# A two-layer attention and mixture-of-experts kernel: the first shared expert is laid among the steps of its attention

## The chip, the core and the metric

One program on one core of a Trainium2 chip. It is measured in microseconds (us) of device time for one execution, from the program's start to its end, as the median of several runs. TensorE is the matrix engine, VectorE, ScalarE and GpSimd the engines for everything elementwise, SyncE issues most transfers (DMAs). In profile lines they are PE (PEld for its weight loads), DVE, ACT, POOL and SP; a q behind a name is the engine's own instruction queue, which issues DMAs.

## What is computed

2048 tokens of 256 numbers, fp32, two layers. Each layer adds an attention and a mixture of experts (MoE), both computed from the same normalised input:

```python
xn = _layernorm(x)
x = x + _L0_attn_ref(xn, ...) + _L0_ffn_ref(xn, ...)     # linear attention, elu + 1, 16 heads, 4 batches of 512 tokens
xn = _layernorm(x)                                       # 32 experts, 8 per token, F = 176, and one shared expert
x = x + _L1_attn_ref(xn, ...) + _L1_ffn_ref(xn, ...)     # gated recurrence over 16 chunks; 8 experts, 2 per token

# routing of layer 0
scores = jax.nn.sigmoid(x @ router_weight.T)             # [tokens, 32]; then 4 of 8 groups, then 8 experts
# one expert
h = jax.nn.silu(x @ wg.T) * (x @ wu.T);  acc + cw[:, None] * (h @ wd.T)
# shared expert, SI = 352
shared = jax.nn.silu(x @ sWg.T) * (x @ sWu.T) @ sWd.T
# attention of layer 0
out = QKV / (QK_sum[..., None] + 1e-08);  return out @ wo.T + bo
```

## The kernel before, in words

The tokens are 16 tiles of 128 (NT = 16), four to a chunk of 512 (NBLK = 4). Each engine has a program of its own, in an order written by hand, with semaphores between them; an engine does its instructions in that order alone.

**Head.** Each chunk is loaded, its mean and variance are taken on VectorE (`norm_stats`, `norm_scale`, result `nmr` L1349), ScalarE applies them (`norm_apply` L1117), TensorE turns the result to have width on partitions (`to_width` L689), ScalarE copies it out (`width_out`). GpSimd adds the attention's output bias `bo` to the tokens in `acc` (L618). `logits0` (L698) makes the router's logits for 8 tiles at a time in one PSUM bank, ScalarE takes their sigmoid (`scores` L1128), VectorE picks the experts (`route0`, six pieces a half), counts them (`count_up` L1405). Then TensorE's eight query products of attention (`query_product` L803), the sums that give each token its slot (`slot_sums` L721 to L725), and VectorE's `place` (L1419 to L1431), which ends in `slot_int`. `find_ends` and `block_experts` follow.

**Scatter.** GpSimd writes every token's row to its 8 places in the list `xg` in DRAM by indirect DMA: 8 passes of 16 (L622), and six for ends (L646, L652), 134 in all. A token's k-th pass is for its k-th lowest expert, so the blocks of the first experts are whole before the last pass. SyncE reads from a table (`need`) how many passes each of the first 32 blocks wants; later ones want all 8.

**Shared expert of layer 0** (`shared_tiles(0, ...)`), beside the scatter: for each tile a gate product (`shared_gate` L747), an up product (L758), SiLU on ScalarE (L1137), their product on VectorE (`sh_h` L1503), three transposes (L767), a copy (`sh_t` L1143), a down product (L778) and an addition to `acc` on VectorE (L1511).

**Attention of layer 0**: then six steps, one for each batch b and two to drain: key and value products for a tile (`kv_product` L828) with bias and minimum on VectorE; states (`state_product` L837), quotients (`ratio_product` L851, VectorE's `ratio`), a turn (`attn_turn` L864) and the output product (`out_product` L873) of earlier batches. VectorE adds the result to `acc` (`attn_add` L1600), which SyncE stores as the start of the accumulator `accs[0]`.

**Blocks.** The lists are cut into 159 blocks of 128 rows (NB0), and 39 in layer 1. SyncE loads a block's rows to one of RING = 25 places, six blocks ahead (`block_rows` L497). TensorE turns them (L921), multiplies by gate and up weights of the block's expert (`block_up` L936), turns the hidden rows (L947) and multiplies by the down weights (`block_down` L960). ScalarE writes the result over the rows and GpSimd adds it in DRAM to one of three accumulators by indirect DMA (L630), in turn, each waiting for the last add of the same accumulator. So:

```python
if g >= RING:
    sp.wait_ge(added_to[ACC_OF[g - RING]], 16 * (adds_before(g - RING) + 1))
```

GpSimd's adds come behind its scatters in its program. Expert weights stand in one area `wgu`: experts 0 to 7 are loaded at the start, 8 to 22 (`experts_in(1)`) after the shared expert, since its weights lie in that area, and 23 to 31 one by one at steps 10 to 18, behind the rows of the block six ahead, since attention's tiles lie there. Block 23 waits for experts 23 to 26 and block 27 for the rest (a block's expert can't have a higher number than the block). Down weights come in seven loads, six of them after attention.

**Barrier between layers.** The accumulators are read back and summed on VectorE (`sum_up`), normalised as before, and turned. `gates1` (L710) gives gates and logits of layer 1 in one product of 360 columns, four banks in turn, each freed by a copy of logits (L1717) and SiLU (L1137). Then the recurrence's two products (L1004), `slot_sums(1)`, `place(1)`, 32 scatters, and beside them layer 1's shared tiles. The blocks of layer 1 run with the recurrence's chunks between them.

Of the kernel before, what the change touches and what calls it, by code (L numbers as in the profile page):

```python
# [33 lines left out]
SC = 3  # L34
# [28 lines left out]
W_EARLY, W_BESIDE = 8, 23  # L63
W_CHUNKS = (0, W_EARLY), (W_EARLY, W_BESIDE), (W_BESIDE, 27), (27, E0)
# [5 lines left out]
LATE_EXPERTS = E0 - W_BESIDE  # L70
# [32 lines left out]
V_BQ, V_ROUTE0 = 0, 2  # L103
V_ROUTE1 = V_ROUTE0 + KD * E0
V_ALL = V_ROUTE1

GATES1 = SHARED + E1
# [7 lines left out]
FILLED = FILLS * (ACCS0 + ACCS1 - 1) + 1  # L115
# [5 lines left out]


BESIDE_SLOT = 23
BESIDE_SLOT1 = next(g for g in range(NB0, ALL_BLOCKS) if g % RING >= BESIDE_SLOT)
# [3 lines left out]
TABLE_AT = 2  # L128
# [11 lines left out]
def build(nc, x_nat, w_attn, sh_gu0, sh_dn0, wgu0, wdn0, vecs, rows, consts, blank1, wgu1, wdn1, sh_gu1, sh_dn1, w_kq,  # L140
          w_og, out):
    with ExitStack() as ctx:
# [30 lines left out]
        BESIDE_AT = SMALL_AT - 8704  # L173
        ZEROS_AT = RING_AT + 8192
# [34 lines left out]
        tot1 = small("tot1", [P, NT, 1])  # L209


        beside = region(BESIDE_AT, SMALL_AT)
        sh_s = beside("sh_s", [P, 2, SHARED])
        sh_h = beside("sh_h", [P, 2, SHARED])
        sh_t = beside("sh_t", [P, 2, SC, P])
        blank = region(ZEROS_AT, BESIDE_AT)
# [4 lines left out]
        early = region(EARLY_AT, BESIDE_W_AT)  # L221
# [9 lines left out]
        shw0 = early("shw0", [P, KD, 2 * SHARED])  # L231
        shd0 = early("shd0", [P, SC, D])
# [17 lines left out]
        over = early("over", [P, E0, NT])  # L250
        passes_ = early("passes_", [1, 2, CAREFUL])


        attn = region(BESIDE_W_AT, RING_AT)
# [5 lines left out]
        before_rows = region(ZEROS_AT + 8192, BESIDE_AT)  # L260
# [65 lines left out]
        w0_in = sem("w0_in")  # L326
# [21 lines left out]
        bo_added = sem("bo_added")  # L348
# [5 lines left out]
        logits_done = sem("logits_done")  # L354
# [92 lines left out]
        def silu_of(t):  # L447

            if t < NT:
                return sh_s[:, t % 2, :]  # L450
            return gates_a[:, t - NT, :] if t - NT < GATES_RING else gates_b[:, t - NT - GATES_RING, :]

        def gate_bank(t):
            return bank[2 * (t % 2)] if t < NT else bank[t % 4]
# [9 lines left out]
        def _(sp):  # L464
# [17 lines left out]
            def block_rows(g):  # L482
# [12 lines left out]
                if g == BESIDE_SLOT1:  # L495
                    sp.wait_ge(sh_dn_mm, 2 * NT)
# [16 lines left out]
            tokens_in(2)  # L513
            tokens_in(3)
            sp.dma_start(w0[:], w_attn).then_inc(w0_in, 16)
            sp.dma_start(shw0[:], sh_gu0).then_inc(shared_in[0], 16)
            sp.dma_start(shd0[:], sh_dn0).then_inc(shared_in[0], 16)
# [3 lines left out]
            for a in range(1, ACCS0 + ACCS1):  # L521
# [11 lines left out]
            sp.wait_ge(sh_dn_mm, NT)  # L533
# [1459 lines left out]
```

## Time and profile before

| what | value |
|---|---|
| three runs | 929.59, 929.63, 933.11 us; median 929.63 |
| profiled execution | 928.9 us, of which 927.1 us are the span |
| TensorE's granted clock, mean | 0.963 of full |
| TensorE busy | 826.2 us (89%), 3722 instructions |
| VectorE, ScalarE, GpSimd busy | 359.3, 315.4, 493.0 us |
| moved by DMA | 148.75 MB, 160 GB/s on average |

The span runs from the first to the last instruction. Busy time of TensorE counts its products with their modelled ends, so it overstates the work where it is full; GpSimd's is the time of its instructions, not of the transfers that they start. Stages: head to 66 us, shared expert 59 to 133, attention 133 to 213, blocks of layer 0 to 623, barrier to 752, blocks of layer 1 to 927.

### The profile page before, as it was taken

How to read it: one execution, taken by the hardware profiler on the slowest of the kernel's cores; microseconds unless marked ns; L12 is line 12 of the kernel's file. 1: busy time of each engine (PE TensorE's matmuls, PEld its weight loads, DVE VectorE, ACT ScalarE, POOL GpSimd, SP SyncE). 2: the span in 40 equal slices, each digit the busy share in tenths (PEclk: the TensorE clock that was granted, in tenths of full speed). 3: DMA queues.
4: the chain of work that ended last, by engine and by line, in shares of the span. 5: the costliest groups of instructions: out<-in, count | busy, mean ns of one | idle time of the engine just before them, and what ended most of it. 6: DMA issues, size and time to landing. Idle time of an engine off the chain costs nothing.

```text
span 927.1 us, 14608 instructions
## 1 busy us (share of the span) xinstructions
PE 826.2 (89%) x3722; PEld 579.6 (63%) x3722; DVE 359.3 (39%) x1081; ACT 315.4 (34%) x846; POOL 493.0 (53%) x386
## 2 busy tenths in 40 slices
PE   2979997977999999999999999980798989999993
PEld 2737764664666666666666666650555766777772
DVE  4562227661223233323322332326146522343445
ACT  4321121112333333333333333332541133443541
POOL 5117777777547288876666656560206616434320
PEclk9998999998999999999999999995899999999997
DMA  9944648377998988887777487659202266432335
GB/s 364 416 180 179 235 156 305 114 242 238 270 259 159 296 147 152 149 140 114 113 113 114 53 217 137 117 103 331 50 0 90 103 181 115 64 34 31 70 80 187
DMA packets 76820, 148.75 MB, mean 160 GB/s; under 512 B 10440, under 2 KB 61256, under 8 KB 74120
## 3 DMA queue, kind: packets, MB, share of 16 engines
q0 software_dynamic: 36864, 54.68, 32.2%
q1 hardware_dynamic: 39304, 91.04, 30.2%
q10 hardware_dynamic: 576, 2.10, 0.6%
q8 instruction: 38, 0.62, 0.3%
q14 instruction: 38, 0.31, 0.1%
HBM read 75.29 MB, written 78.25 MB: 166 GB/s over the span
## 4 chain that ended last, share of the span: by engine, by line
PE 68%; POOL 12%; DVE 5%; issue 5%; DMA 5%; ACT 2%; SPq 2%; DVEq 0%; ACTq 0%; POOLq 0%
PE banks L936 23%; PE banks L960 17%; POOL xg L622 12%; PE banks L921 4%; PE banks L947 4%; DMA xb<-xg 3%; PE banks L710 2%; PE banks L778 2%; PE banks L758 2%; PE banks L803 2%; PE banks L698 2%; PE banks L1004 1%; PE banks L1072 1%; PE banks L1076 1%; PE banks L1050 1%
## 5 line engine op out<-in xcount | busy, mean ns | idle before, releaser
L630 POOL DMA_INDIRECT accs<-xb x198 | 309.0, 1560 | 244.4 <-ACT xb L1215 157.9
L936 PE MATMUL banks<-wgu,xt 128*128 x636 | 233.9, 464 | 0.3 <-ACT xt L1205 0.3
L622 POOL DMA_INDIRECT xg<-tok,slot_int x160 | 158.3, 990 | 131.3 <-DVE slot_int L1431 81.0
L1655 DVE SCALAR_TENSOR_TENSOR hid<-sg,xb,banks 128x176 f32<-128x176 f32 x198 | 78.6, 397 | 348.8 <-ACT sg L1211 347.0
L960 PE MATMUL banks<-wd,ht 88*128 x636 | 181.8, 379 | 1.2 <-DVE ht L1648 1.2
L1205 ACT COPY xt<-banks 128x256 f32<-128x256 f32 x198 | 73.8, 373 | 237.8 <-PE banks L921 237.5
L936 PEld LDWEIGHTS banks<-wgu,xt 128*128 128x128 f32 x636 | 97.3, 192 | 40.8 <-issue 25.9
L960 PEld LDWEIGHTS banks<-wd,ht 88*128 88x128 f32 x636 | 96.3, 191 | 41.1 <-issue 26.0
L921 PE MATMUL banks<-cst,xb 128*128 128x128 f32 x396 | 108.1, 275 | 9.4 <-DMA xb<-xg 8.0
L947 PE MATMUL banks<-cst,hid 128*88 128x128 f32 x396 | 107.8, 273 | 0.0
L1215 ACT COPY xb<-banks 128x256 f32<-128x256 f32 x198 | 73.9, 373 | 82.5 <-PE banks L960 82.5
L921 PEld LDWEIGHTS banks<-cst,xb 128*128 128x128 f32 x396 | 56.0, 142 | 52.3 <-DMA xb<-xg 9.9
L1648 DVE COPY ht<-banks 88x256 f32<-88x256 f32 x198 | 83.1, 420 | 7.8 <-PE banks L947 7.8
L1211 ACT ACTIVATE sg<-banks 128x176 f32<-128x176 f32 x198 | 63.8, 322 | 2.6 <-PE banks L936 2.5
L936 PE MATMUL banks<-gu,xt 128*128 x156 | 56.8, 462 | 0.4 <-ACT xt L1205 0.4
L947 PEld LDWEIGHTS banks<-cst,hid 128*88 128x88 f32 x396 | 47.9, 121 | 11.4 <-DVE hid L1655 0.4
L778 PE MATMUL banks<-shd,sh_t 128*128 128x256 f32 x192 | 48.2, 388 | 1.1 <-ACT sh_t L1143 1.1
L689 PE MATMUL banks<-cst,tok 128*128 128x128 f32 x64 | 13.7, 387 | 39.1 <-ACT tok L1117 34.2
L960 PE MATMUL banks<-dn,ht 88*128 x156 | 44.7, 381 | 1.0 <-DVE ht L1648 0.8
L758 PE MATMUL banks<-shw,xn 128*128 128x352 f32 x128 | 45.7, 481 | 0.0
L778 PEld LDWEIGHTS banks<-shd,sh_t 128*128 128x128 f32 x192 | 37.5, 196 | 12.2 <-ACT sh_t L1143 1.6
L689 PEld LDWEIGHTS banks<-cst,tok 128*128 128x128 f32 x64 | 11.3, 205 | 41.2 <-ACT tok L1117 28.8
(234 smaller groups left out, 880.0 us busy)
## 6 DMA issues: line engine op xcount, KB each, us to landing
xb<-xg SPq DMA_DIRECT2D x198, 144.5 KB, 3.2
accs<-zeros SPq DMA_DIRECT2D x16, 544.0 KB, 21.3
wgu<-in_wgu SPq DMA_DIRECT2D x1, 5280.0 KB, 17.5
xg<-in_blank SPq DMA_DIRECT2D x4, 1156.0 KB, 11.9
wd<-in_wdn SPq DMA_DIRECT2D x6, 704.0 KB
xg<-blank_rows SPq DMA_DIRECT2D x3, 1156.0 KB, 15.7
wgu<-in_wgu SPq DMA_DIRECT2D x9, 352.0 KB, 14.8
accs<-xb POOLq DMA_INDIRECT x198, 3.8
```

Of the source, the lines that this page charges most:

```text
L622: pool.indirect_dma_start(xg[n], bass.IndirectOffsetOnAxis(ap=(slot_int1 if n else slot_int)[:, t, k:k + 1], axis=0), tokw[:, t, :], None) ...
L630: pool.indirect_dma_start(accs[a], bass.IndirectOffsetOnAxis(ap=xb[:, g % RING, ROW_ID:ROW].bitcast(U32), axis=0), rows_of(g)[:, 0:D], Non ...
L758: mm = pe.matmul(bank[2 * (t % 2) + 1][:, 0:SHARED], xn[:, k, t % NT * P:(t % NT + 1) * P], w[:, k, :], start=k == 0, stop=k == 1)
L778: mm = pe.matmul(bank[5 + t % 2][:, 0:D], sh_t[:, t % 2, c, :], w[:, c, :], start=c == 0, stop=c == SC - 1, skip_group_check=True)
L921: mm = pe.transpose(bank[4][:, k * P:(k + 1) * P], rows_of(g)[:, k * P:(k + 1) * P], eye)
L936: mm = pe.matmul(bank[2 + g % 2][:, 0:2 * F0], xt[:, g % 2, k, :], w[:, bass.ds(expert[g], 1), k, :].rearrange("p a n -> p (a n)"), start= ...
L947: mm = pe.transpose(bank[6][0:FH, c * P:(c + 1) * P], hb_[:, g % 2, c * FH:(c + 1) * FH], eye)
L960: mm = pe.matmul(bank[7][:, 0:D], ht[:, g % 2, c, :], w, start=c == 0, stop=c == 1, skip_group_check=True)
L1205: v.copy(xt[:, g % 2].rearrange("p k n -> p (k n)"), bank[4][:, 0:D]).then_inc(xt_done, 1)
L1215: v.copy(rows_of(g)[:, 0:D], bank[7][:, 0:D]).then_inc(y_done, 1)
L1648: v.tensor_copy(ht[:, g % 2].rearrange("p c n -> p (c n)"), bank[6][0:FH, 0:D]).then_inc(ht_done, 1)
L1655: v.scalar_tensor_tensor(out=hb_[:, g % 2, :], in0=sg[:, g % 2, :], scalar=weight, in1=bank[2 + g % 2][:, F0:2 * F0], op0=ALU.mult, op1=AL ...
```

## The change

- Shared expert of layer 0: its gate products move into the head and carry the 32 router columns (`gates`, 384 columns, six banks `GATE_BANKS` in turn); `logits0` is gone. VectorE copies the logits out (`logits`, at places written down in `LOGITS_AT`), then ScalarE's SiLU writes the gate to `gates0`, 16 tiles of it. Up products, hidden products, turns and down products go among attention's six steps; the hidden rows are made in place, in both layers. Turns and down products come two steps behind up products.
- The down product and attention's output product of a tile go into one PSUM sum, and one addition brings both to `acc`. `sh_add` of layer 0 is gone. `bo` is no longer added by GpSimd: it is the first content of accumulator 1, loaded there by SyncE.
- `slot_sums(0)` stands ahead of the last query product. `find_ends`, `block_experts`, `expert_table` and `block_needs` lie among VectorE's work in attention's first steps.
- The shared weights lie at experts 19 to 22, so `experts_in(1)` brings 8 to 18 and waits no longer for the shared expert; 19 to 31 come one by one at steps 10 to 22, and blocks 19 and 25 wait for 19 to 24 and 25 to 31. SyncE asks for the first six blocks' rows one batch's store earlier.
- Normalising: in the head each chunk's scale comes right behind its statistics. In the barrier `sum_up(c + 1)`, then `norm_scale(c)`, then the next statistics; ScalarE applies before it takes the next root, and the last two width copies lie behind the first and second group of SiLUs. The gates of layer 1 use six banks, and the recurrence waits for the SiLUs of those it takes.

```diff
-W_EARLY, W_BESIDE = 8, 23
-W_CHUNKS = (0, W_EARLY), (W_EARLY, W_BESIDE), (W_BESIDE, 27), (27, E0)
+W_EARLY, W_LATE, W_BESIDE = 8, 19, 23
+W_CHUNKS = (0, W_EARLY), (W_EARLY, W_LATE), (W_LATE, 25), (25, E0)
-LATE_EXPERTS = E0 - W_BESIDE
+LATE_EXPERTS = E0 - W_LATE
+GATE_BANKS = 0, 1, 2, 3, 5, 7
+LOGITS_AT = (8, 9), (10,), (), (11, 12), (13, 14, 15)
...
 SyncE
+            sp.dma_start(shw0[:], sh_gu0).then_inc(shared_in[0], 16)
+            tokens_in(2)
+            tokens_in(3)
             sp.dma_start(vec[:], vecs).then_inc(rows_in, 16)
             sp.dma_start(row[:], rows.partition_broadcast(P)).then_inc(rows_in, 16)
...
+            sp.dma_start(accs[1].rearrange("(p r) d -> p r d", p=P),
+                         row[:, R_BO:R_BO + D].unsqueeze(1).to_broadcast([P, ROWS // P, D])).then_inc(filled, 16)
+            for a in range(2, ACCS0 + ACCS1):
...
-            sp.wait_ge(sh_dn_mm, NT)
             experts_in(1)
-            sp.wait_ge(kv_mm, NT)
-            down_weights_in(0)
             for b in range(BATCH):
+                if b == BATCH - 2:
+                    sp.wait_ge(kv_mm, NT)
+                    sp.wait_ge(sh_up_mm, NT)
+                    down_weights_in(0)
                 sp.wait_ge(attn_added, 4 * b + 4)
                 sp.dma_start(accs[0][blk(b), :].rearrange("(p j) d -> p j d", j=4), acc[:, 4 * b:4 * b + 4, :])\
                     .then_inc(acc_st, 16)
-            for g in range(AHEAD):
-                block_rows(g)
+                if b == BATCH - 2:
+                    for g in range(AHEAD):
+                        block_rows(g)
...
                 if 0 <= g - LATE_EXPERT_AT < LATE_EXPERTS:
-                    e = W_BESIDE + g - LATE_EXPERT_AT
+                    e = W_LATE + g - LATE_EXPERT_AT
...
 GpSimd
-            for c in range(NBLK):
-                pool.wait_ge(nat_normed, c + 1)
-                x = acc[:, 4 * c:4 * c + 4, :]
-                v.tensor_tensor(x, x, row[:, R_BO:R_BO + D].unsqueeze(1).to_broadcast([P, 4, D]), ALU.add)\
-                    .then_inc(bo_added, 1)
...
 TensorE
+            def gates(c):
+                n = c // NBLK
+                w, many = (shw1, GATES1) if n else (shw0, GATES0)
+                pe.wait_ge(normed, 2 * c + 2)
+                pe.wait_ge(shared_in[n], 32 if n else 16)
+                for t in range(4 * c, 4 * c + 4):
+                    if t % NT >= len(GATE_BANKS):
+                        pe.wait_ge(sh_silu, t - len(GATE_BANKS) + 1)
...
-            slot_sums(0)
-            shared_tiles(0, beside_tile0)
+            for c in range(NBLK):
+                to_width(c, 0)
+                to_width(c, 1)
+                if c >= 1:
+                    gates(c - 1)
+            gates(NBLK - 1)
+            pe.wait_ge(weights0_in, 32)
             for b in range(BATCH):
                 query_product(b, 0)
+                if b == BATCH - 1:
+                    slot_sums(0)
                 query_product(b, 1)
...
+            def up_product(t):
+                if t >= 1:
+                    pe.wait_ge(sh_hid, t)
...
+                    mm = pe.matmul(bank[3][:, 0:SHARED], xn[:, k, t * P:(t + 1) * P],
...
+            def out_product(t):
+                result = out_bank(t)[:, 0:D]
+                pe.wait_ge(sh_turned, t + 1)
...
+                for c in range(SC):
+                    pe.matmul(result, sh_t[:, t % 2, c, :], shd0[:, c, :], start=c == 0, stop=False,
+                              skip_group_check=True)
                 b, j = divmod(t, 4)
                 pe.wait_ge(attn_turned, 2 * b + 2)
...
+                    mm = pe.matmul(result, at_[:, k, j * P:(j + 1) * P], w0[:, k, 3 * D:4 * D],
+                                   start=False, stop=k == 1, skip_group_check=True)
...
 block_up, block_down
+                    if g == 0:
+                        pe.wait_ge(attn_added, NT - 1)
...
 ScalarE, head
+            for h in range(2):
+                for c in (2 * h, 2 * h + 1):
+                    for t in range(4 * c, 4 * c + 4):
+                        shared_silu(t)
+                    if h == 0:
+                        width_out(2 + c)
+                scores(h)
...
 VectorE, head
+                norm_scale(c)
+            for t in range(HT):
+                logits(t)
...
+            for piece in range(5):
+                route0(0, piece)
+                for t in LOGITS_AT[piece]:
+                    logits(t)
+            for piece in range(5):
+                route0(1, piece)
```

An attention step on TensorE (b from 0 to 5; kv and up of batch b, state and ratio of b - 1, the rest of b - 2) is now, in this order: kv 0, turn 0, up 0, state 0, hidden turn 0, state 1, kv 1, turn 1, ratio 0, up 1, hidden turn 1, ratio 1, kv 2, out 0, ratio 2, up 2, hidden turn 2, ratio 3, kv 3, out 1, up 3, hidden turn 3, out 2, out 3.

## Rows read from the trace of the kernel before

**Rows 1.** The page's part 4: shares of the chain that ended last.

```profile
PE 68%; POOL 12%; DVE 5%; issue 5%; DMA 5%; ACT 2%; SPq 2%; DVEq 0%; ACTq 0%; POOLq 0%
```

**Rows 2.** Windows by stage: each engine's busy us (instructions), TensorE's clock, DMA.

```profile
60.00:133.00 73.00, 66.36 (x273) 48.08 (x272) 23.57 (x85) 14.67 (x33) 51.09 (x53) 0.95 0.44 163
133.00:213.00 80.00, 66.06 (x291) 44.99 (x289) 50.07 (x133) 12.92 (x17) 61.53 (x61) 0.96 0.64 219
...
300.00:620.00 320.00, 319.86 (x1537) 221.84 (x1535) 99.06 (x258) 123.56 (x385) 206.30 (x135) 1.00 0.76 142
```

**Rows 3.** Timeline of the head: start, us, engine, line, what [idle before].

```profile
9.06 0.16 DVE L1349 SCALAR_TENSOR_TENSOR nmr<-mean_var,rstd 128x4 f32<-128x4 f32 x1
...
12.65 1.20 DVE L1349 SCALAR_TENSOR_TENSOR nmr<-mean_var,rstd 128x4 f32<-128x4 f32 x1
...
28.64 0.39 ACT L1128 ACTIVATE score<-banks 128x256 f32<-128x256 f32 x1 [2.28 <-PE banks L698]
...
40.03 0.39 ACT L1128 ACTIVATE score<-banks 128x256 f32<-128x256 f32 x1 [7.19 <-PE banks L698]
...
48.25 1.23 DVE L1405 TENSOR_TENSOR_SCAN upto<-reset,mask 128x512 f32<-128x512 f32 x1
```

**Rows 4.** Timelines of TensorE and VectorE at the slot sums.

```profile
55.48 1.88 PE L721 MATMUL banks<-upto,ones 128*128 128x512 f32 x2
...
59.26 0.69 DVE L1419 TENSOR_TENSOR over<-banks,cst 128x512 f32<-128x512 f32 x1 [5.42 <-PE banks L725]
```

**Rows 5.** TensorE's timeline: attention's end, and block 21's turn.

```profile
206.91 5.41 PE L873 MATMUL banks<-w,a_turned 128*128 128x256 f32 x16 [0.73 <-ACT a_turned L1190]
...
273.36 0.33 PE L921 MATMUL banks<-cst,xb 128*128 128x128 f32 x1 [2.07 <-DMA xb<-xg]
```

**Rows 6.** SyncE's own timeline, around the blocks' begin.

```profile
215.26 5.45 SPq L497 DMA_DIRECT2D xb<-xg  x6
220.76 0.43 SPq L479 DMA_DIRECT2D wd<-in_wdn  x1
...
251.47 3.04 SPq L497 DMA_DIRECT2D xb<-xg  x1
```

**Rows 7.** GpSimd's timeline: first scatter, and four adds.

```profile
65.94 1.17 POOL L622 DMA_INDIRECT xg<-tok,slot_int  x1 [38.46 <-DVE slot_int L1431]
...
238.95 1.61 POOL L630 DMA_INDIRECT accs<-xb  x1 [0.30 <-issue]
...
250.59 1.55 POOL L630 DMA_INDIRECT accs<-xb  x1 [6.29 <-DMA accs<-xb]
...
305.27 1.55 POOL L630 DMA_INDIRECT accs<-xb  x1 [0.30 <-issue]
319.45 1.55 POOL L630 DMA_INDIRECT accs<-xb  x1 [12.63 <-DMA accs<-xb]
```

**Rows 8.** The page's part 6: DMA issues, KB each, median us to landing.

```profile
wgu<-in_wgu SPq DMA_DIRECT2D x9, 352.0 KB, 14.8
accs<-xb POOLq DMA_INDIRECT x198, 3.8
```

**Rows 9.** Groups in 55 to 218 us: busy us, mean ns, idle before.

```profile
L1511 DVE TENSOR_TENSOR acc<-banks,acc 128x256 f32<-128x256 f32 x16 | 6.8, 424 | 13.2 <-PE banks L778 13.2
```

**Rows 10.** Timelines of ScalarE and TensorE in the barrier.

```profile
644.09 2.08 ACT L1117 ACTIVATE tok<-acc,nmr,rstd 128x256 f32<-128x256 f32 x4
...
659.72 1.28 ACT L1137 ACT_TABLE_LOAD   x1
661.01 1.53 ACT L1137 ACTIVATE gates_a<-banks 128x352 f32<-128x352 f32 x4
...
661.62 6.65 PE L710 MATMUL banks<-shw,xn 128*128 128x360 f32 x16 [2.59 <-ACT gates_a L1137]
...
670.33 9.92 PE L710 MATMUL banks<-shw,xn 128*128 128x360 f32 x32 [1.19 <-ACT gates_a L1137]
...
693.82 0.59 PE L721 MATMUL banks<-upto,ones 128*128 128x128 f32 x2
```

More of the change, by code:

```diff
@@ L830, in kv_product, with hidden_turn @@
                 mm.then_inc(kv_mm, 1)
+            def up_product(t):
+                if t >= 1:
+                    pe.wait_ge(sh_hid, t)
+                else:
+                    pe.wait_ge(q_biased, 2 * BATCH)
+                for k in range(KD):
+                    mm = pe.matmul(bank[3][:, 0:SHARED], xn[:, k, t * P:(t + 1) * P],
+                                   shw0[:, k, GATES0:SHARED0_W], start=k == 0, stop=k == 1)
+                mm.then_inc(sh_up_mm, 1)
+            def hidden_turn(t):
+                b, j = divmod(t, 4)
+                pe.wait_ge(sh_hid, t + 1)
+                if b == BATCH - 1:
+                    pe.wait_ge(kv_biased, NT)
+                    pe.wait_ge(sh_turned, t - 1)
+                elif j < 2:
+                    pe.wait_ge(attn_turned, 2 * b + j + 1)
+                else:
+                    pe.wait_ge(sh_turned, t)
+                for c, at in enumerate((0, P, SHARED - P)):
+                    mm = pe.transpose(turn_bank(t)[:, c * P:(c + 1) * P], gates0[:, t, at:at + P], eye)
+                mm.then_inc(sh_tp, 1)
             def state_product(b, hb):
@@ L880, in _ @@
                     kv_product(4 * b)
-                    kv_product(4 * b + 1)
+                if b == 1:
+                    expert_row(0)
+                if last:
+                    attn_turn(b - 2, 0)
+                if now:
+                    up_product(4 * b)
                 if before:
                     state_product(b - 1, 0)
+                if last:
+                    hidden_turn(4 * (b - 2))
+                if before:
                     state_product(b - 1, 1)
+                if now:
+                    kv_product(4 * b + 1)
+                if last:
+                    attn_turn(b - 2, 1)
+                if before:
+                    ratio_product(4 * (b - 1))
+                if now:
+                    up_product(4 * b + 1)
+                if last:
+                    hidden_turn(4 * (b - 2) + 1)
+                if before:
+                    ratio_product(4 * (b - 1) + 1)
                 if now:
@@ L1016, in _ @@
                 if c >= 1:
-                    gates1(c - 1)
-            gates1(NBLK - 1)
+                    gates(NBLK + c - 1)
+            gates(2 * NBLK - 1)
             recurrence_product(0)
@@ L1189, in attn_out @@
                     act.wait_ge(projected, 4 * b)
-                v.copy(at_[:, k, :], bank[6 + k]).then_inc(attn_turned, 1)
+                v.copy(at_[:, k, :], bank[6]).then_inc(attn_turned, 1)
             for b in range(BATCH + 2):
@@ L1263, in _ @@
             v.activation(std[:, 0, :], rec_k[:], ACT.Sigmoid, scale=-1.0).then_inc(kq_act, 1)
-            shared_tiles(NT, lambda t: None)
+            for t in range(NT, 2 * NT):
+                shared_turned(t)
             def chunk_keys(c):
@@ L1599, in attn_add @@
                 dve.wait_ge(projected, t + 1)
-                v.tensor_tensor(acc[:, t, :], bank[2 + t % 2][:, 0:D], acc[:, t, :], ALU.add).then_inc(attn_added, 1)
+                v.tensor_tensor(acc[:, t, :], out_bank(t)[:, 0:D], acc[:, t, :], ALU.add).then_inc(attn_added, 1)
             for b in range(BATCH + 2):
-                now, before, last_ = b < BATCH, 1 <= b <= BATCH, b >= 2
+                now, before, last = b < BATCH, 1 <= b <= BATCH, b >= 2
                 if now:
                     kv_bias(4 * b)
-                    kv_bias(4 * b + 1)
+                    shared_hidden(4 * b)
                 if before:
```

367 lines of the change are left out of this document (160 added, 207 removed).

## The prediction

> **What bounds the kernel now.** I read the chain that ended last first: TensorE has 68% of it, GpSimd's scatter 12% [rows 1]. Then the work of each engine by stage [rows 2]: in 60 to 133 us (layer 0's shared expert) and in 133 to 213 us (its attention) TensorE is busy 66.4 and 66.1 us; in 300 to 620 us it is busy without a gap and runs 1537 instructions, 12 to a block (two transposes in, four up, two transposes, four down), so 128 blocks at 2.49 us [rows 2]. Third, the order of time around the joints. TensorE ends attention at 212.3 us [rows 5], the first six blocks' rows are asked for at 215.3 us [rows 6]. GpSimd scatters all this time, from 65.9 us to 238.7 us, and only then adds the first result [rows 7]: 172.8 us for 134 scatters, 1.29 us each. The rows of block 25 and later reuse a slot of the ring of 25 and need block 0's add, so the last scatter bounds the blocks as attention does. What is worth having is what brings forward the moment from which the blocks run unbroken.
>
> That moment today: block 21's rows, asked for at 251.5 us, come at 273.4 us, TensorE resumes [rows 5, 6] and never stops again until 620. Block 25's first product is 5 blocks, 12.4 us, behind: about 286 us. (The turn of a block's rows stands one block ahead of its first product.)
>
> **Head (0 to 66 us).** Router columns ride in the gate products: 16 tiles x 2 halves of 384 columns in place of two groups of 32-column ones. A tile of 360 columns takes 9.92/8 = 1.24 us warm and 1.6 us on a slow clock [rows 10], so 384 take 1.32 and 1.7 us: 22 us of TensorE in all. Today the scores come at 28.6 and 40.0 us and the scan over the mask at 48.3 us [rows 3]; its slot sums can't start before 55.5 us, since the eight query products stand ahead of them [rows 4].
>
> After, by hand. Normalising is faster: each chunk's scale no longer waits for the next chunk's statistics, and GpSimd's bias add is gone. VectorE's nmr took 0.16 us alone and 1.20 us beside that add [rows 3], three times on the chain to ScalarE: I take 3 us for it in a gain of some 4 us. The Trainium skill, "SBUF — State Buffer", section "Who interferes with whom", says that a VectorE instruction with two SBUF inputs is blocked by a GpSimd one that reads SBUF. The two rows agree with it; had the 1.20 us another cause, the sum would be 3 us worse.
>
> Gates then run about 15.5 to 40 us. The first scores come after eight gates, two SiLU groups and their copies: about 32.7 us, 4 later. The second wait for tile 15's logits, which VectorE copies after piece 4 of the first half (about 42), for the last SiLU, and for one table load of 1.28 us: about 44.3 us, again 4 later. The scan starts 8 us after, 52, and ends 53.3. Slot sums now stand ahead of the last query product, and seven of them (512 columns, so 1.32 x 512/384 = 1.76 us each, from 40.4) are done by 52.7. So slot sums at 53.3 instead of 55.5 us; The combine weights then keep VectorE 4.4 us (today from the scan's end, 49.5, to 53.8, where its wait of 5.42 us begins [rows 3, 4]), to 57.7. From placing to the first scatter it is 59.3 to 65.9 = 6.7 us [rows 4, 7]. The scatter starts at 64.4 us: 1.5 us earlier; I allow 5 either way.
>
> The change adds two ScalarE table switches here (SiLU, sigmoid, SiLU, sigmoid instead of one sigmoid). A load is 1.28 us and the SiLU starts right behind it, at 661.01 after 659.72 [rows 10]. The Trainium skill, "ScalarE: Activation LUTs", section "What ACT_TABLE_LOAD costs", adds a drain of 1.38 us to each; with it the scatter would start 1 to 3 us later, inside the allowance. The row decides.
>
> **Shared expert among attention.** Removed: 16 gate products of 352 columns, 1.24 x 352/360 = 1.21 us each, = 19.4 us; the other 47.0 of the stage's 66.4 us move into attention's steps, beside its 66.1: 113 us of TensorE from about 58.7 us. The 14 us in which TensorE stood idle in attention (80 - 66.1) fill with up and down products, which depend on other results. I leave 8 us of stalls: some 4 while VectorE still places slots and finds ends, the rest in the last two steps, where no products are left to fill. VectorE has 23.6 + 50.1 us of work in those 114 us and doesn't bind. Attention ends near 180 us instead of 212.3; bounds 172 (no stall) and 195 (all of today's 14 us stays, plus the 6 of the shared stage). The 16 additions of the shared result, 424 ns each on VectorE [rows 9], go away into the PSUM sum. I count them as nothing, since TensorE covers them; were VectorE the bound, they'd be worth 6.8 us.
>
> **Where the 32 us go.** Blocks can start at once: rows 0 to 5 are asked for one step earlier, and the two scatter passes that they want were over 38 scatters in, by 115 us. 25 blocks would end at 180 + 62 + 2 = 244 us. But block 25 needs (a) its rows, after add 0; (b) experts 25 to 31, since the third load chunk now begins at 19 and one expert goes out per step from step 10: expert 31 at step 22, behind rows 28, behind add 3. Before, its step was 18, waiting for no add. So: first add 238.95 - 1.5 = 237.4 us. An add lands 3.8 us (median) after issue [rows 8], here 1.6 more for the instruction; today add 3 starts 11.6 us after add 0, waiting for its accumulator under crowded DMA [rows 7]. Less crowded I take 5.6 (three adds of 1.55 + 0.30, their pitch when nothing waits): starts 243, lands 248.5. Rows 28 and expert 31 go out at 249. An expert took 14.8 us to land in the crowd; the smallest, an add, takes 3.8 [rows 8]; with the queue otherwise drained I take 8, nearer the add: block 25 begins at **257 us** (bounds 253 with 3.8 us; 270 with 14.8 and add 3 as late as today). Against 286: **29 us**.
>
> Is the queue drained? Down weights (6 of 704 KB), ten experts and rows 6 to 24 start at about 185 instead of 220.8 us. Today the rows-21 request landed 52.6 us after the first of these; at worst that is 238 us after the change. The four experts more that must be loaded late (19 to 22) make experts 19 to 24 a condition of block 19, which lands near 240: block 25 at 255. So this path ties with the other and doesn't beat it; it is why the range is open upwards.
>
> From there 2.49 us a block. The adds catch up at 1.86 us, and the blank rows stored at step 40, which held the adds for 12.6 us [rows 7], come with about ten blocks in hand (25 us): 0 us, at most 4.
>
> **Barrier between layers.** Today TensorE's chain there: first normalised chunk 644.1, gates wait 2.59 and 1.19 us for SiLU, gates end 680.1, the two recurrence products follow, slot sums at 693.8 [rows 10]. After: scale(0) runs before the next statistics, first apply at 642.4 us; six gate banks instead of four take the two waits for SiLU out; the width copy of chunk 2 comes behind four SiLUs, within the cover of a running group of gates (5 us). My chain of gates: 650.8 to 657.1, 658.1 to 663.1, 664.1 to 669.1, 669.1 to 674.1: 6 us earlier. Recurrence, slot sums, scatter and the shared tiles all shift with it: **6 us** (3 to 7). In-place hidden tiles in layer 1 free the ring one transpose later, 0.5 us, behind the scatters: nothing. Behind 752 us nothing changes.
>
> **Sum.** 29 + 6 = 35 us of the profiled execution's 928.9 (span 927.1) gives 893.9; the median of the runs shown is 929.63, so **894 us**.
>
> **Rivals.**
> 1. *Ring doesn't bind* (chance 0.08). Blocks run on from 180 us; block 25 at 244 to 250: another 7 to 13 us, 881 to 887. For: an add and a load that land in 3.8 us each bring it near. Against: add 0 can't land before 242 whatever TensorE does.
> 2. *DMA crowd moves with the work* (0.17). Experts and rows still land 15 to 20 us late, block 25 at 264 to 272: gain 14 to 22 + 6, 901 to 909. For: today's 21.9 us for one request of rows [rows 5, 6], and the scatter beside it now lasts to the end.
> 3. *Attention stretches* (0.10). In-order queues with one up bank: each up product waits for VectorE's product of the tile before, a table of handovers per tile. From 193 us on attention is the bound (193 + 64 = 257); at 205 the gain is 17 + 6: 906.
> 4. *Slower* (0.06): the same handover, larger. Slower needs attention's end past 286 - 64 + 6 = 228 us, 48 us over mine: 3 us lost on each of 16 tiles. A whole shared tile takes 4 us today; only a queue order in which VectorE waits at each step for TensorE's later product gives that. At 4 us a tile, 945 us.
>
> No change: 0.02 (scatter bound unmoved, with loads as crowded as today, and barrier gain lost). Forecast: 0.57. Together: faster than 0.5% (5 us, about what tells a change from none) 0.92, within 0.02, slower 0.06. Range: 8 in 10 from rival 1's near end and through most of rival 2: 884 to 909.
>
> **What would show it.** First scatter at 64 us and not past 70. TensorE busy over 85% from 75 to 165 us, attention's end near 180. Then about 25 blocks, a gap of 8 to 15 us on TensorE that ends near 257 on experts' or rows' DMA, and none until 590. Gates of layer 1 without waits for SiLU, slot sums 35 us earlier. Wrong if the gap ends past 264, if the first scatter is past 70, or if attention ends past 193.

## The result, and the profile after

The changed kernel takes 891.57 us (median of 4 runs, 890.50 to 892.78), the kernel before 929.61 us in the same comparison (4 runs, 927.07 to 933.11): a ratio of 0.959, 95% interval 0.956 to 0.962, 38 us less. The profiled execution lasted 892.78 us with a span of 890.7 us, 36.4 us under the span before. I had predicted 894 (884 to 909).

The chain that ended last, its shares, answering to [rows 1]:

```profile
PE 63%; POOL 12%; DMA 8%; DVE 7%; issue 6%; ACT 2%; SPq 1%; DVEq 0%; ACTq 0%; POOLq 0%
```

TensorE's share fell from 68% to 63% and DMA's rose from 5% to 8%: of it the adds in DRAM (`accs<-xb`) have 3.6% and loads of experts 2.6%. The windows by stage, as [rows 2] (length, then busy us and instructions of PE, PEld, DVE, ACT and POOL, then TensorE's clock, DMA share, GB/s):

```profile
57.00:74.00 17.00, 14.94 (x42) 7.05 (x41) 14.90 (x62) 3.97 (x4) 8.93 (x9) 1.00 0.19 70
74.00:172.00 98.00, 92.25 (x460) 70.13 (x459) 52.80 (x140) 18.16 (x30) 75.02 (x75) 1.00 0.68 236
172.00:252.00 80.00, 66.33 (x294) 43.94 (x292) 19.38 (x50) 25.11 (x75) 60.93 (x58) 0.94 0.90 269
252.00:300.00 48.00, 47.06 (x218) 32.44 (x219) 13.63 (x36) 17.23 (x54) 29.50 (x19) 0.96 0.96 217
300.00:590.00 290.00, 289.40 (x1391) 200.80 (x1390) 89.73 (x233) 111.76 (x348) 198.99 (x129) 1.00 0.75 135
```

Attention with the shared expert in it takes 115 us instead of two stages of 153, and TensorE idles 7.8 us in it. From 172 to 252 us it idles 13.7 us, then hardly any more.

**Head.** ScalarE's, VectorE's and TensorE's timelines (start, us, engine, line, what, idle before), to lay beside [rows 3, 4]. First ScalarE:

```profile
17.26 2.07 ACT L1139 ACTIVATE tok<-acc,nmr,rstd 128x256 f32<-128x256 f32 x4 [0.45 <-DVE nmr L1374]
...
30.33 0.42 ACT L1151 ACTIVATE score<-score 128x256 f32<-128x256 f32 x1
...
40.97 1.28 ACT L1151 ACT_TABLE_LOAD   x1
42.26 0.42 ACT L1151 ACTIVATE score<-score 128x256 f32<-128x256 f32 x1
```

Then VectorE's scan over the mask:

```profile
50.44 1.22 DVE L1430 TENSOR_TENSOR_SCAN upto<-reset,mask 128x512 f32<-128x512 f32 x1
```

And TensorE's timeline at the slot sums:

```profile
51.72 1.97 PE L712 MATMUL banks<-upto,ones 128*128 128x512 f32 x2 [0.86 <-DVE upto L1430]
```

The scores come 1.7 and 2.2 us later than before (28.64 and 40.03), the scan 2.2 us later, and yet the slot sums 3.8 us earlier: the query products start 1.5 us earlier (38.30 instead of 39.81), the last of them now stands behind the slot sums, and these wait for nothing but the scan.

**Attention's end and the blocks' begin.** TensorE's timeline: the last output product, the three waits for a transfer, and the last product of layer 0 (answers to [rows 5]).

```profile
171.23 1.03 PE L874 MATMUL banks<-w,a_turned 128*128 128x256 f32 x4
...
218.87 0.48 PE L942 MATMUL banks<-cst,xb 128*128 128x128 f32 x1 [2.44 <-DMA xb<-xg]
...
231.73 1.54 PE L959 MATMUL banks<-wgu,xt 128*128 x2 [6.59 <-DMA wgu<-in_wgu]
...
252.94 1.51 PE L959 MATMUL banks<-wgu,xt 128*128 x2 [3.92 <-DMA wgu<-in_wgu]
...
591.80 1.13 PE L985 MATMUL banks<-wd,ht 88*128 x4 [0.60 <-DVE ht L1677]
```

The second wait is block 19's, for experts 19 to 24; the third is block 25's, for experts 25 to 31. SyncE's own timeline (as [rows 6]) shows the first six blocks' rows, expert 31, and the blank rows of layer 1 (L507, `blank_blocks` at step 40):

```profile
163.74 5.92 SPq L498 DMA_DIRECT2D xb<-xg  x6
...
248.05 0.44 SPq L478 DMA_DIRECT2D wgu<-in_wgu  x1
...
282.47 4.00 SPq L507 DMA_DIRECT2D xg<-in_blank  x5
```

GpSimd's timeline, as [rows 7]: the first scatter, add 0, add 3, and the two adds held by the blank rows.

```profile
62.59 1.15 POOL L621 DMA_INDIRECT xg<-tok,slot_int  x1 [53.86 <-DVE slot_int L1456]
...
235.79 1.62 POOL L629 DMA_INDIRECT accs<-xb  x1 [0.31 <-issue]
...
241.44 1.55 POOL L629 DMA_INDIRECT accs<-xb  x1 [0.30 <-issue]
...
296.20 1.55 POOL L629 DMA_INDIRECT accs<-xb  x1 [9.56 <-DMA accs<-xb]
304.71 1.55 POOL L629 DMA_INDIRECT accs<-xb  x1 [6.96 <-DMA accs<-xb]
```

**Barrier.** TensorE's timeline, as [rows 10]: from the second group of gates on there is no wait for a SiLU.

```profile
629.77 5.01 PE L701 MATMUL banks<-shw,xn 128*128 128x360 f32 x16
...
635.48 9.85 PE L701 MATMUL banks<-shw,xn 128*128 128x360 f32 x32
645.17 13.90 PE L1030 MATMUL banks<-xn,kq 128*128 128x512 f32 x32
658.90 0.60 PE L712 MATMUL banks<-upto,ones 128*128 128x128 f32 x2
```

The first product of the first block of layer 1, before and then after, in TensorE's timelines:

```profile
752.62 2.02 PE L936 MATMUL banks<-gu,xt 128*128 x6
...
716.22 2.02 PE L959 MATMUL banks<-gu,xt 128*128 x6
```

The 36.4 us in order of time: layer 0's last product starts at 591.80 instead of 622.41 us (30.6 less); from there to the first block product of layer 1 it is 124.4 instead of 130.2 us (5.8 less); the rest is 174.5 us in both.

### The profile page after: what moved, and what is told of

It reads as the page before. It is cut to its first block, busy times and chain, and to the rows that moved or that the text cites. A ratio compares the mean times of both kernels' runs of the same rounds, so it can differ in the third digit from the quotient of the medians.

```text
span 890.7 us, 14450 instructions
## 1 busy us (share of the span) xinstructions
PE 804.7 (90%) x3658; PEld 559.6 (63%) x3658; DVE 354.4 (40%) x1081; ACT 318.0 (36%) x849; POOL 484.1 (54%) x382
## 3 DMA queue, kind: packets, MB, share of 16 engines
q1 hardware_dynamic: 41496, 91.04, 32.4%
## 4 chain that ended last, share of the span: by engine, by line
PE 63%; POOL 12%; DMA 8%; DVE 7%; issue 6%; ACT 2%; SPq 1%; DVEq 0%; ACTq 0%; POOLq 0%
PE banks L959 22%; PE banks L985 16%; POOL xg L621 11%; PE banks L942 4%; PE banks L970 4%; DMA accs<-xb 4%; PE banks L701 4%; DMA wgu<-in_wgu 3%; PE banks L755 2%; PE banks L737 2%; PE banks L1030 2%; PE banks L1094 2%; PE banks L1098 1%; PE banks L1072 1%; PE banks L1076 1%
## 5 line engine op out<-in xcount | busy, mean ns | idle before, releaser
L688 PE MATMUL banks<-cst,tok 128*128 128x128 f32 x64 | 11.9, 349 | 37.1 <-ACT tok L1139 33.9
L701 PE MATMUL banks<-shw,xn 128*128 128x384 f32 (+1 forms) x128 | 43.5, 499 | 0.0
L701 PEld LDWEIGHTS banks<-shw,xn 128*128 128x128 f32 x128 | 25.4, 202 | 15.5 <-issue 2.3
L959 PEld LDWEIGHTS banks<-gu,xt 128*128 128x128 f32 x156 | 23.8, 191 | 10.8 <-issue 7.0
## 6 DMA issues: line engine op xcount, KB each, us to landing
xg<-in_blank SPq DMA_DIRECT2D x4, 1156.0 KB, 12.8
wgu<-in_wgu SPq DMA_DIRECT2D x13, 352.0 KB, 14.3
wgu<-in_wgu SPq DMA_DIRECT2D x1, 3872.0 KB, 13.4
```

The source lines that it names most:

```text
L701: mm = pe.matmul(gate_bank(t)[:, 0:many], xn[:, k, t % NT * P:(t % NT + 1) * P], w[:, k, 0:many], start=k == 0, stop=k == 1)
L959: mm = pe.matmul(bank[2 + g % 2][:, 0:2 * F0], xt[:, g % 2, k, :], w[:, bass.ds(expert[g], 1), k, :].rearrange("p a n -> p (a n)"), start= ...
```

## The experiments

The twelve kernels were measured in three groups, each on one chip with the kernel before beside it: e1 to e4 (before 927.57 us), e5 to e8 (929.27), e9 to e12 (928.89). The changed kernel itself stood at a ratio of 0.959 on one chip and 0.964 on another, so kernels are compared within a group where that is possible, and small steps by their traces. Block 25's first product stands between 251.4 and 254.0 us in the traces of the changed kernel, e4, e6, e8 and e12, whose edits aren't meant to move it, so a microsecond or two there tells nothing.

**e4: the changed kernel again**, the base of the first group.

> The changed kernel as it is, on the same chip as the other three, to compare them with: 0.959 of the time before, 890 to 893 us.

894.89 us, ratio 0.964 (0.962 to 0.966). Its gaps: 8.2 us before 227.2, 1.4 before 244.3, 7.5 before 253.95 (block 25). First scatter 62.14, first add 236.56 us. TensorE's timeline, block 25 and the last product of layer 0:

```profile
253.95 1.54 PE L959 MATMUL banks<-wgu,xt 128*128 x2 [7.54 <-DMA wgu<-in_wgu]
...
593.72 1.13 PE L985 MATMUL banks<-wd,ht 88*128 x4 [0.60 <-DVE ht L1677]
```

**e1: the scatter later.** 26 fills of a scratch tile on GpSimd ahead of the first scatter.

```diff
             pool.wait_ge(placed, 1)
+            for n in range(26):
+                v.memset(idle[:], 0.0).then_inc(pool_chain, 1)
+                pool.wait_ge(pool_chain, 3 + n)
```

> The changed kernel, and 26 memsets of GpSimd (128x256, about 0.35 us each, some 9 us together) ahead of its first scatter. Nothing of the computation changes. Theory (the unbroken run of blocks begins a fixed time after GpSimd's first add): first add later by the 9 us, block 25's first product at 262 instead of 252.9 us, total later by 8 to 9 us, about 900. Rival (attention's end and the crowd of loads set it, the adds have slack): total later by 0 to 3 us.

902.24 us, ratio 0.971 (0.969 to 0.974). GpSimd's timeline, first scatter and first add:

```profile
70.71 1.21 POOL L622 DMA_INDIRECT xg<-tok,slot_int  x1 [0.29 <-POOL idle L639]
...
245.03 1.62 POOL L630 DMA_INDIRECT accs<-xb  x1 [0.30 <-issue]
```

And TensorE's timeline, block 25 and the last product:

```profile
262.70 1.54 PE L963 MATMUL banks<-wgu,xt 128*128 x2 [6.02 <-DMA wgu<-in_wgu]
...
602.45 1.12 PE L989 MATMUL banks<-wd,ht 88*128 x4 [0.60 <-DVE ht L1681]
```

8.6 us on the scatter are 8.5 on the first add, 8.75 on block 25 and 8.7 on the last product; 7.35 on the time. A later end of the scatter passes through one for one, so it has no slack: in the changed kernel the scatter's end and what hangs on it (the adds and, behind add 3, expert 31) set the moment from which the blocks run unbroken. That an earlier scatter would gain as much is not shown: no run makes it earlier alone.

**e2 and e9: TensorE later.** Products that nobody reads, 12 or 36, between attention's last output product and block 0.

```diff
+            for _ in range(12):     # e9: 36
+                pe.matmul(bank[5][:, 0:BLK], eye, cst[:, C_START:C_START + BLK], start=True, stop=True, ...)
             blocks_begin(0)
```

> The changed kernel, and 12 products of 128x512 (0.86 us each warm, 10.3 us) on TensorE between the last output product and the first block, into a bank that nobody reads. Theory (attention's end has 10 us or more of slack): blocks begin at 182.4 instead of 172.1 us, the waits of 2.4 and 6.6 us ahead of block 19 vanish, block 25 stays at 252.9 and the total within 2 us of 891.6. Rival (attention's end sets the blocks): total later by 10 us, 902.

> As e2, but 36 products of 128x512 instead of 12 between attention's last out product and the first block, 31.4 us by e2's 10.46 us for 12. The products are thrown away. Theory: e4's TensorE waits 17.1 us for transfers between 172 and 262 us, at a slow clock behind each gap; so the first 17 to 20 us of delay are free and the rest costs one for one: 11 to 14 us above e4's 894.9, 906 to 909, with no gap left before block 25 and the first block at about 203 us. Rival: loads and rows are themselves pushed back by TensorE's delay (each is asked for behind a block or an add), so the gap stays and more of the 31 us shows: 915 or more. Other rival: the adds bound the blocks long after 262 us and swallow it: below 900.

They bring block 0's first turn to 181.76 and 202.41 us, where e4 has it at 171.32: 10.4 and 31.1 us later.

e2: 894.66 us, ratio 0.964 (0.962 to 0.966): nothing lost. Block 25 starts at 254.39 and the last product at 593.93 us, e4's times within half a microsecond. e9: 901.53 us, ratio 0.972 (0.965 to 0.978), about 7 us above e4's ratio, less than the 11 to 14 expected. TensorE's timeline in e9, first and last block:

```profile
202.41 0.38 PE L942 MATMUL banks<-cst,xb 128*128 128x128 f32 x2
...
601.92 1.12 PE L985 MATMUL banks<-wd,ht 88*128 x4 [0.60 <-DVE ht L1679]
```

Between them it waits for no transfer and its granted clock is 1.00 in every window from 203 to 590 us. The last product is 8.2 us later than e4's, for 31.1 us put in: 23 us of slack. Some 17 are the waits that e4 has there; of the other 6, 5 are products at a slow clock, of which e9 has none: in e4 it is 4.90 us from block 19's first product to block 20's and 5.06 us from block 25's to block 26's, where a block takes 2.50 us at full clock. Neither rival of e9 shows: expert 31 was asked for at 249.47 us, in e4 at 248.84, so the loads came hardly later for TensorE's delay.

So of the 41 us by which e4's attention ends sooner than before (171.5 instead of 212.3) the blocks use 18. Their last product is 28.7 us sooner. What makes up the difference can be read from the trace before, though no run tries it alone: TensorE waited 5.9 us there for block 0's rows, which the change asks for one batch earlier (it waits for none now), 2.1 us for block 21's, and ran the first blocks at a slow clock (0.60 in 218 to 226 us).

**e3: finer waits for the late experts.** Eight conditions in place of two (19, 20, 21 to 22, 23 to 24, 25, 26 to 27, 28 to 29, 30 to 31), so that block 19 no longer waits for expert 24.

```diff
-W_CHUNKS = (0, W_EARLY), (W_EARLY, W_LATE), (W_LATE, 25), (25, E0)
+LATE_AT_ = 19, 20, 21, 23, 25, 26, 28, 30, 32
+W_CHUNKS = ((0, W_EARLY), (W_EARLY, W_LATE)) + tuple(zip(LATE_AT_, LATE_AT_[1:]))
```

> The changed kernel with the late experts 19 to 31 in eight parcels (19, 20, 21-22, 23-24, 25, 26-27, 28-29, 30-31) that blocks wait for by themselves, in place of two (19-24, 25-31); loads and their order are the same. Theory (the gaps at blocks 19 and 25 come from the chunks' size, behind them only rows 25 and their add): no wait at block 19, block 25 starts when its rows have come, 245 to 247 us, total 883 to 886. Rival (DMA crowd: whatever is waited for comes late): waits move to rows or other parcels and add up to the same 13 us, total 890 to 893.

894.64 us, ratio 0.964 (0.961 to 0.966): a miss, nothing gained. The waits for experts are gone and those for rows add up to 7.1 us in 170 to 300 us, but TensorE's timeline has a gap where the changed kernel has none:

```profile
307.23 0.47 PE L943 MATMUL banks<-cst,xb 128*128 128x128 f32 x1 [6.72 <-DMA xb<-xg]
```

What is behind it stands in GpSimd's timeline of the same kernel, right after the blank rows went out (SyncE, 282.74 us, five transfers):

```profile
303.68 1.55 POOL L630 DMA_INDIRECT accs<-xb  x1 [14.66 <-DMA accs<-xb]
```

The adds stood still, so the ring's places came free late and the rows that TensorE wanted next were late; e5 tries this.

**e5: e3 and the blank rows at step 100. e6: the blank rows alone.**

```diff
-BLANK1_AT = 40
+BLANK1_AT = 100
```

> The finer waits of e3 (experts 19 to 31 in eight parcels) with one edit more: the 5.6 MB of blank rows for layer 1 are stored at step 100 instead of step 40. In e3's trace the gaps before block 25 are gone (7.1 us of waits in 170 to 300 us instead of 13.4 to 17.1), but a new one of 6.7 us stands at 307 us, right behind the blank stores of 282.7 us, for which the adds had waited 14.7 us. Theory: the ring stands at no backlog at step 40 when the early gaps go, so the store's crowd, which my prediction priced at 0 (at most 4) us, reaches TensorE; at step 100 it finds the adds caught up. Expected: last product of layer 0 some 6 to 8 us earlier than e3's 593.2, time 887 (885 to 890), about 7 below e3 and e4. Rival: whatever loads come early, TensorE has one gap of that size somewhere, the sum of waits being set by the adds: 892 to 895, with a gap at another place.

> The changed kernel with that edit alone: the blank rows at step 100 instead of 40. Its TensorE has no wait at 300 us, since its gaps at 227 and 250 us gave the adds the time that the store took. Theory: no gain, 893 to 895, because the 17 us lost before block 25 came first. Rival: the waits are independent terms and the blank rows cost the changed kernel something as well (through slower adds and rows after 282 us): 888 to 891.

e5: 885.20 us (884.32 to 889.88), ratio 0.956 (0.947 to 0.965); e6: 893.07 us (891.74 to 894.09), ratio 0.963 (0.954 to 0.971). The runs of the two don't overlap (their ratios' intervals, which hold the scatter of the kernel before as well, do): 8 us by the medians. TensorE's timeline in e5, its two larger gaps (a third, at 250.67 us, is 1.0) and the last product, then e6's last product:

```profile
221.76 0.48 PE L943 MATMUL banks<-cst,xb 128*128 128x128 f32 x1 [4.68 <-DMA xb<-xg]
...
234.41 0.33 PE L943 MATMUL banks<-cst,xb 128*128 128x128 f32 x1 [2.76 <-DMA xb<-xg]
...
584.75 1.13 PE L986 MATMUL banks<-wd,ht 88*128 x4 [0.60 <-DVE ht L1678]
...
591.95 1.93 PE L985 MATMUL banks<-wd,ht 88*128 x4 [0.60 <-DVE ht L1677]
```

The last product is 7.2 us earlier than e6's. The stores (now at 400 us) still hold an add, for 12.8 us before 420.05 us, and TensorE doesn't feel it: in 300 to 584 us it is busy 283.4 of 284 us. The two edits are worth 8 us together and nothing each: an early gap hides the store, the store hides the early gap. e5 has the lowest median of all the kernels here.

**e11: e5 with the late experts from step 4 on** instead of 10 (`LATE_EXPERT_AT = 4`).

> e5's kernel with the late experts asked for from step 4 on instead of 10, so that expert 31 goes out at step 16, behind no add. Theory: e5's remaining gaps of 4.7 and 2.8 us (at 222 and 234 us) wait for rows in the crowd of 98% DMA share, not for experts; bringing the experts forward adds to that crowd, so nothing is won or the gaps grow: 885 to 890. Rival: the gaps come from the tail of the queue, and a queue emptied earlier lets rows behind the adds land sooner: 881 to 884, better than e5.

890.32 us (887.89 to 891.36), ratio 0.957 (0.951 to 0.964): not better. On its chip it is 5 us above e5's median on another, by the ratios 1.4 us, and its last product, at 587.66 us, is 2.9 us behind e5's. TensorE's timeline, the two larger of its gaps:

```profile
213.34 0.33 PE L943 MATMUL banks<-cst,xb 128*128 128x128 f32 x1 [3.45 <-DMA xb<-xg]
...
226.26 0.48 PE L943 MATMUL banks<-cst,xb 128*128 128x128 f32 x1 [3.51 <-DMA xb<-xg]
```

With 2.2 us before 202.15 and 2.2 before 238.61 it has four gaps for rows, 11.3 us, where e5 has three, 8.5 us. In 190 to 215 us the DMA share is 1.02 (e5 0.98). My reading, which no run separates, is that every expert brought forward stands in front of rows that are wanted sooner.

**e7: the barrier's edits alone, on the kernel before.** For instance:

```diff
-            for c in range(NBLK):
-                sum_up(c)
-                if c >= 1:
-                    norm_scale(NBLK + c - 1)
+            sum_up(0)
+            norm_stats(NBLK)
+            for c in range(NBLK):
+                if c + 1 < NBLK:
+                    sum_up(c + 1)
+                norm_scale(NBLK + c)
+                if c + 1 < NBLK:
+                    norm_stats(NBLK + c + 1)
```

> The kernel before with the barrier's edits alone (sum of the next chunk ahead of the scale, ScalarE applies before the next root, two width copies behind the SiLU groups, six gate banks, the recurrence's wait). Theory: first apply 1 to 2 us earlier, gates without waits for SiLU, slot sums 6 to 7 us earlier, time 6 to 8.5 us less than before: 920 to 922. Rival: the barrier's gain in the changed kernel was partly the blocks' (a tail of adds that ended earlier): 3 us or less, 925 to 927.

917.86 us (915.23 to 922.23), ratio 0.989 (0.980 to 0.998). The interval, 2 to 18 us, is wide; the trace is sharper. TensorE's timeline, last product of layer 0 and the second pair of turns of layer 1's first blocks:

```profile
621.41 1.12 PE L961 MATMUL banks<-wd,ht 88*128 x4 [0.60 <-DVE ht L1650]
...
745.70 0.41 PE L922 MATMUL banks<-cst,xb 128*128 128x128 f32 x2 [0.89 <-ACT xt L1207]
```

From the one to the other it is 124.3 us, where the kernel before has 130.0 (to its turns at 752.37) and the changed one 124.2 (715.97): the barrier's edits bring 5.7 us by themselves, without the blocks' gain.

**e10 and e8: the bias.** e10 takes GpSimd's bias addition out of the kernel before; e8 gives it back to the changed kernel.

```diff
-            for c in range(NBLK):
-                pool.wait_ge(nat_normed, c + 1)
-                x = acc[:, 4 * c:4 * c + 4, :]
-                v.tensor_tensor(x, x, row[:, R_BO:R_BO + D]..., ALU.add).then_inc(bo_added, 1)
```

> The kernel before with one edit: GpSimd's bias addition in the head is gone and the bias is the first content of accumulator 1. Theory of my prediction: VectorE's nmr takes 0.16 us instead of 1.2, 1.1 and 1.1 us for chunks 1 to 3, the last apply ends 3 us earlier than 25.1 us, and all behind it on TensorE's chain too: first scatter at about 63 us, time 1 to 3 us less than before. Rival: the loads of the head (chunks 2 and 3 lie behind the vectors in the queue) or TensorE's own work set the end of the head, so nmr gets short and the scatter stays at 65.9 us: no change.

> The changed kernel with the bias addition given back to GpSimd in the head (accumulator 1 filled with zeros again, attention's additions wait for the bias). Theory: VectorE's nmr takes 1.1 to 1.2 us again for three chunks instead of 0.16 us, the last apply ends some 3 us later, the first scatter starts 2 to 3 us later than 62.6 us, and by e1's slope (7.4 us of time for 8.6 us of scatter start) the time is 2 to 2.5 us above e4's: 896 to 897. Rival: nmr's length had another cause, or the head is bound behind the normalising: nmr stays at 0.16 us, or the scatter starts at the same time, 894 to 895.

e10: 926.30 us (10 runs, 919.91 to 935.31), ratio 0.997 (0.993 to 1.000): 3 us by the medians, as expected, but the interval reaches no change; its profile is of the longest of its runs, 935.31 us, so I read only the head from it. VectorE's timeline there:

```profile
12.10 0.16 DVE L1344 SCALAR_TENSOR_TENSOR nmr<-mean_var,rstd 128x4 f32<-128x4 f32 x1
15.77 0.16 DVE L1344 SCALAR_TENSOR_TENSOR nmr<-mean_var,rstd 128x4 f32<-128x4 f32 x1
19.43 0.16 DVE L1344 SCALAR_TENSOR_TENSOR nmr<-mean_var,rstd 128x4 f32<-128x4 f32 x1
```

The three are 0.16 us instead of 1.20, 1.05 and 1.05. In the kernel before each of the slow ones ends with the addition that GpSimd was doing; the first, from 12.65 to 13.85 us [rows 3], lies beside this one, which ends at 13.83:

```profile
11.49 2.34 POOL L618 TENSOR_TENSOR acc<-acc,row 128x1024 f32<-128x1024 f32 x1 [2.97 <-ACT tok L1117]
```

In e10 the last apply ends at 21.7 instead of 25.1 us, and the first scatter starts at 61.72 instead of 65.94 us.

e8: 891.49 us (888.33 to 893.22), ratio 0.962 (0.954 to 0.971), as e6 beside it: nothing lost, where I had expected 2 us. GpSimd's timeline in e8 says why:

```profile
13.37 9.28 POOL L622 TENSOR_TENSOR acc<-acc,row 128x1024 f32<-128x1024 f32 x4 [4.93 <-DMA row<-in_rows]
```

The new order of loads brings `row` behind all tokens, so these additions start at 13.4 us and lie beside one nmr only, the last, which takes 1.26 us (16.79) where the three before it take 0.16. The last apply starts 0.8 us later than in the changed kernel and the scatter at 62.56 us, the same. The price of working beside GpSimd is real; in this order nobody pays it.

**e12: attention's additions done twice**, the first time into scratch: 16 more VectorE instructions of some 0.42 us.

```diff
+                v.tensor_tensor(over[...], out_bank(t)[:, 0:D], acc[:, t, :], ALU.add)
                 v.tensor_tensor(acc[:, t, :], out_bank(t)[:, 0:D], acc[:, t, :], ALU.add).then_inc(attn_added, 1)
```

> The changed kernel in which VectorE does each of attention's 16 additions of the result to the tokens twice, the first time into scratch that nobody reads: 16 more instructions of some 0.42 us, 6.8 us of VectorE among attention's steps, as much as the joined PSUM sum took away. Theory: TensorE covers them and attention's end has slack, so the time stays within 1 us of e4's 894.9. Rival: VectorE stands on TensorE's path in attention's last steps (TensorE waited 2.8 us for ratios there) and the ring's start follows attention: 897 to 901.

893.25 us (891.24 to 894.40), ratio 0.961 (0.954 to 0.967), last product at 592.09 us (591.80 in the changed kernel): no cost. The joined PSUM sum saves VectorE time that it has to spare.

## Why the prediction was right, and where its steps missed

The time, its sign and the two places of the gain were right. By its own steps:

**Head.** Predicted scores at 32.7 and 44.3, scan 52, slot sums 53.3, scatter 64.4 us; measured 30.3, 42.3, 50.4, 51.7 and 62.6: each some 2 us early, in the allowance of 5. The missed size is the normalising: the last apply came 5.7 us earlier, not 4. Of it 3.4 us are the bias addition's by e10, for which I had taken 3. The rest I put to the scale that follows its statistics directly: the first nmr starts at 7.03 us, where the kernel before and e10 have it at 9.06 and 9.11, behind the second chunk's statistics. The loads were reordered at the same time, and no run separates the two. Beside GpSimd's additions nmr took 1.05 to 1.26 us, without them 0.16, in e10 and in e8 alike. The Trainium skill, "SBUF — State Buffer", section "Who interferes with whom", has it that a VectorE instruction with two SBUF inputs contends with a GpSimd one that reads SBUF; both runs agree. The table loads took 1.28 us and nothing more: 40.97 to 42.26, the next function right behind, and the instruction before ended at 40.95. The Trainium skill, "ScalarE: Activation LUTs", section "What ACT_TABLE_LOAD costs", puts a drain of 1.38 us to each switch; no trace here has it, and the measurement decides.

**Attention's end** was forecast at 180 us and came at 172.3, the lower bound. The stalls were right, 7.8 us for 8. The work was not: 107.2 us instead of 113. I had added up busy times of two stages whose clock was 0.95 and 0.96 [rows 2]; filled up, TensorE runs them at 1.00, and 113 x 0.955 is 108. The miss cost the forecast nothing, as attention's end had slack: e2 shows it for 10 us, and e9's 23 us of slack put the end from which attention decides at about 195 us. My own bound was 193.

**Block 25** was forecast at 257 us and came at 252.94, hardly under the near bound of 253. The parts: first add 235.8 for 237.4; add 3 at 241.4 for 243, since no add waited, and landed 6.2 us later for 5.5; expert 31 asked for at 248.05 for 249, landing within 4.9 us where I took 8. e1 shows the step itself, one for one. The form was wrong: not one gap of 8 to 15 us behind 25 blocks, but three of 2.4, 6.6 and 3.9, together 13. The one that I had counted as a tie, block 19's, ended at 231.7 where I had the load landing near 240.

**After block 25** I counted nothing, and 1.8 us were lost. TensorE's timelines, block 25's first product before, then block 26's after (block 25's, at 252.94, is shown above):

```profile
285.34 0.76 PE L936 MATMUL banks<-wgu,xt 128*128 x2
...
257.22 0.76 PE L959 MATMUL banks<-wgu,xt 128*128 x2
```

From block 25's first product to layer 0's last it was 337.1 us and is 338.9. All of it is in block 25 itself: behind the gap it takes 4.28 us instead of 2.50, at a granted clock of 0.58 (252.9 to 257 us), and from block 26 on both kernels keep the same pitch. So 32.4 us at block 25 (285.34 to 252.94) are 30.6 at the last product, where I had 29 (286 to 257). It is in part luck that the sum came so near: block 25 came 4 us sooner than I forecast, and the slow restart, which my sum put at nothing, took 1.8 back.

**Blank rows**: 0 us, at most 4, was right for this kernel but for a wrong reason. I gave it ten blocks in hand. e3 shows that the hand was empty once the early gaps had gone: 6.7 us.

**Barrier.** 6 us forecast, 5.8 measured, 5.7 alone. The way there was a little different: the last add starts 7.4 us behind the last product instead of 4.7 (it waited for transfers), so the first apply comes 1.7 us later after the last product and not 1.7 earlier; from that apply to the gates' end it is 30.0 instead of 36.0 us, as the missing waits for SiLU promised. The other runs have 4.9 to 7.4 us between last product and last add, so I don't put that delay to the change.

**Rivals.** "Ring doesn't bind" is refuted by e1, "DMA crowd moves with the work" in its size (experts still land after 14.3 us in the median, but the last one, behind the adds, in under 5), "attention stretches" by the 7.8 us of stalls. What stays open: whether an earlier scatter would gain what a later one costs, what the earlier request for the first rows is worth alone, and how much of e11's 5 us is the chip's.

## What to carry to other kernels

Find the moment from which the bound engine never stops again, and price an edit by how far it moves that moment: 41 us off attention's end were worth 18 here, while each microsecond of delay of the scatter cost one. Gaps in a row hide each other, so try removing them together (finer waits 0, blank rows 0, both 8 us) and look for the next one a few dozen microseconds on. Busy time measured beside stalls includes a slow clock: scale it by the granted clock before adding it up into a filled stage.

## What the runs showed of the hardware that I had not expected

A short gap of TensorE costs more than its length. Windows of the changed kernel around the gap of 6.6 us and behind the one of 3.9 (the clock is the third number from the end):

```profile
231.00:236.00 5.00, 4.27 (x10) 2.74 (x11) 0.36 (x1) 0.59 (x2) 3.78 (x5) 0.51 0.58 211
236.00:249.00 13.00, 13.00 (x63) 8.82 (x62) 3.83 (x11) 4.87 (x16) 9.63 (x7) 1.00 0.85 188
252.90:257.00 4.10, 4.06 (x11) 2.62 (x12) 0.17 (x1) 0.59 (x2) 3.03 (x3) 0.58 0.92 160
```

At 0.51 of full, near the lower level of 1.2 GHz, two up products take 1.54 us, later 0.76. By this a block takes 4.28 us behind the changed kernel's gap of 3.9, and 4.90 and 5.06 behind e4's of 8.2 and 7.5, instead of 2.50. It isn't the gap's length alone that decides: the first turn of rows took 0.48 us behind the changed kernel's gap of 2.44 us, and 0.33 us behind e5's of 2.76.

VectorE's small instruction beside GpSimd's large one waited for what was left of it: the three slow nmr of the kernel before end at 13.85, 18.40 and 22.95 us, GpSimd's additions at 13.83, 18.38 and 22.94.

The five stores of blank rows hold a running sequence of GpSimd's adds for 9.6 to 14.7 us, at step 40 and at step 100 alike.
